# Products that hold TensorE's clock, earlier statistics and another layout of the work ahead of a recurrence

## What was changed

Products with the identity are put in front of named waits of TensorE: 16 at the start, 32 ahead of the stacks of keys, and 62 in the slots of the turns -2 and -1, where there was one per turn. The factors of tiles 6 to 15 are worked out before the first pair is prepared and no more during pairs 0 and 1, and `normal` of pairs 2 and 3 with its transposes stands earlier. Part of the statistics' operations goes from GpSimd to VectorE. For tile 0 alone the single-column chains (Möbius, and the middle of the logarithm) run on VectorE, with GpSimd keeping the powers ahead of them. The slots of tile 1's scores, exponentials and value products are other ones.

```diff
@@ -177,17 +177,22 @@
       47, 48, 49, 52, 52, 52, 53)
 FILL_1 = ()
 FILL_2 = ()
-EARLY_FILL = (25,)
+START_FILL = (8, 8)
+STACK_FILL = {(0, 1): 5, (1, 0): 5, (1, 1): 3, (2, 0): 3, (2, 1): 2, (3, 0): 1, (4, 0): 1, (5, 0): 1, (6, 0): 1, (7, 0): 7, (7, 1): 3}
+EARLY_FILL = {(-2, 53): 1, (-2, 56): 13, (-2, 57): 4, (-2, 58): 1, (-2, 61): 1, (-1, 0): 4, (-1, 4): 1, (-1, 5): 3,
+              (-1, 9): 1, (-1, 10): 3, (-1, 12): 2, (-1, 16): 1, (-1, 17): 2, (-1, 19): 1, (-1, 23): 1, (-1, 26): 1,
+              (-1, 39): 1, (-1, 47): 1, (-1, 49): 3, (-1, 50): 3, (-1, 51): 1, (-1, 52): 1, (-1, 54): 3, (-1, 57): 4,
+              (-1, 58): 1, (-1, 59): 4}
 TAIL = 42
 HEAVY = {Z_TURN, T2_TURN, *WO, *F1, *Y1_TURN, *F2, *O_TURN}
 
-FIRST_UNIT_AT = (4, 4, 4, 4, 5, 8, 12, 12, 18, 18, 18, 21, 21, 21, 21, 22, 22, 22, 24, 24, 24, 27, 29, 31, 32, 32, 32,
-                 32, 36, 37, 38, 40)
-FIRST_EXP_AT = (10, 10, 10, 10, 10, 10, 12, 18, 20, 22, 22, 22, 24, 24, 24, 28, 28, 28, 28, 28, 29, 29, 29, 34, 34,
-                35, 35, 35, 37, 37, 37, 43)
-FIRST_CHUNK_AT = (10, 14, 15, 15, 15, 15, 16, 16, 16, 16, 16, 16, 16, 17, 21, 21, 22, 22, 22, 24, 24, 24, 24, 24, 24,
-                  24, 24, 24, 31, 31, 31, 31, 31, 31, 31, 32, 32, 32, 33, 33, 35, 35, 37, 37, 37, 37, 37, 37, 38, 38,
-                  38, 38, 38, 38, 38, 40, 45, 46, 48, 48, 49, 57, 57, 57)
+FIRST_UNIT_AT = (4, 6, 6, 6, 6, 7, 9, 11, 12, 15, 15, 16, 17, 18, 19, 19, 20, 20, 21, 23, 24, 25, 26, 27, 28, 31, 35,
+                 35, 35, 38, 38, 40)
+FIRST_EXP_AT = (4, 4, 6, 9, 10, 10, 10, 12, 14, 16, 18, 19, 20, 21, 23, 23, 25, 25, 27, 27, 27, 29, 30, 31, 31, 32,
+                33, 33, 35, 39, 40, 42)
+FIRST_CHUNK_AT = (7, 13, 14, 15, 15, 15, 15, 16, 17, 17, 18, 19, 19, 19, 19, 19, 19, 20, 20, 20, 21, 24, 24, 24, 24,
+                  24, 24, 24, 26, 26, 26, 26, 27, 27, 27, 27, 30, 30, 32, 32, 34, 34, 36, 36, 36, 36, 36, 36, 43, 43,
+                  44, 45, 48, 48, 49, 52, 52, 52, 54, 54, 54, 54, 57, 57)
 FIRST_QUERY = {0: (*Q_PE, Q_BIAS), 1: (Q_SQUARE,), 2: (Q_SUM,), 3: (Q_FACTOR,), 9: Q_SCALE}
 STACK_1 = {0: (QT[0],), 1: (QT[1],), 4: (QE[1], QE_V[1])}
 STACK_2 = {14: (Q1[0],), 15: (Q1[1],), 16: (QR,), 17: (Q2,), 18: (Q3,), 58: (QT[0],), 60: (QE[0], QE[1])}
...
-                link(g.tensor_scalar(sc(12, n, o), sc(12, n, o), 1e-6, 0.0, ALU.add, ALU.max))
+            def log_b(part, mean, var, alpha, beta, n, o=0):
+
+                if part:
...
                 link(g.tensor_tensor(alpha, sc(14, n, o), sc(11, n, o), ALU.mult))
                 link(g.tensor_tensor(sc(15, n, o), alpha, mean, ALU.mult))
@@ -498,13 +496,14 @@
             def logs_a(part, o, n):
 
                 pool.wait_ge(s["st_v"], 2 * part + 1)
-                log_a(bna[:, o:o + n, 0], bna[:, o:o + n, 1], n, o)
-                g.tensor_copy(sc(16, n, o), sc(3, n, o)).then_inc(s["st_g"], 1)
+                power(sc(17, n, o), sc(1, n, o), 0, n)
+                g.tensor_scalar(sc(16, n, o), sc(17, n, o), EPS, MAXN, ALU.max, ALU.min).then_inc(s["st_g"], 1)
+                g.tensor_scalar(sc(2, n, o), sc(17, n, o), EPS, None, ALU.max).then_inc(s["st_g"], 1)
 
             def logs_b(part, o, n):
 
                 pool.wait_ge(s["st_n"], part + 1)
-                log_b(bna[:, o:o + n, 0], bna[:, o:o + n, 1], alpha_all[:, o:o + n], beta_all[:, o:o + n], n, o)\
+                log_b(part, bna[:, o:o + n, 0], bna[:, o:o + n, 1], alpha_all[:, o:o + n], beta_all[:, o:o + n], n, o)\
                     .then_inc(s["st_g"], 1)
 
             def clips(m):
@@ -538,7 +537,7 @@
...
                     clips(m + 1)
-                if m == 1:
+                if m == 0:
                     logs_b(1, FIRST, TILES - FIRST)
                 restart()
...
@@ -564,10 +563,14 @@
             pool.wait_ge(s["kev_v"], TILES)
             g.memset(hist[:], 0.0).then_inc(s["gmem"], 1)
 
-            def mobius(n_tanh, ss_w, dot, ss_x, p_out, q_out, tm_g, tm_a, i1):
+            def mobius_norm(ss_w, tm_g):
 
                 power(sc(20), ss_w, 0, 1)
                 g.tensor_scalar(sc(20), sc(20), EPS, None, ALU.max).then_inc(tm_g, 1)
+
+            def mobius(n_tanh, ss_w, dot, ss_x, p_out, q_out, tm_g, tm_a, i1):
+
+                mobius_norm(ss_w, tm_g)
                 pool.wait_ge(tm_g, i1)
                 then(g.tensor_tensor(sc(22), sc(20), halves[:, 2, 0:1], ALU.pow))
                 then(g.tensor_scalar(sc(25), dot, 2.0, None, ALU.mult))
@@ -584,23 +587,25 @@
                 then(g.tensor_tensor(p_out, sc(27), sc(29), ALU.mult))
                 return g.tensor_scalar(q_out, sc(30), sc(29), sc(23), ALU.mult, ALU.mult)
 
-            def log_first(mean, var):
-
-                link(g.tensor_scalar(sc(0), mean, mean, var, ALU.mult, ALU.add))
...
+
+                if i != 0:
+                    link(g.tensor_scalar(sc(0), mean, mean, var, ALU.mult, ALU.add))
+                    link(g.tensor_scalar(sc(1), sc(0), float(D), 0.0, ALU.mult, ALU.max))
...
 
-            def log_second(mean, var, alpha, beta):
-
-                link(g.tensor_tensor(sc(9), sc(8), sc(8), ALU.mult))
-                link(g.tensor_scalar(sc(10), sc(9), 0.2, 1.0 / 3.0, ALU.mult, ALU.add))
-                link(g.tensor_scalar(sc(10), sc(10), sc(9), 1.0, ALU.mult, ALU.add))
-                link(g.tensor_scalar(sc(10), sc(10), sc(8), sc(5), ALU.mult, ALU.add))
...
+                    link(g.tensor_scalar(sc(10), sc(9), 0.2, 1.0 / 3.0, ALU.mult, ALU.add))
+                    link(g.tensor_scalar(sc(10), sc(10), sc(9), 1.0, ALU.mult, ALU.add))
+                    link(g.tensor_scalar(sc(10), sc(10), sc(8), sc(5), ALU.mult, ALU.add))
+                    link(g.tensor_tensor(sc(11), sc(10), sc(13), ALU.mult))
+                    link(g.tensor_scalar(sc(12), sc(11), sc(11), var, ALU.mult, ALU.mult))
+                    link(g.tensor_scalar(sc(12), sc(12), 1e-6, 0.0, ALU.add, ALU.max))
                 power(sc(14), sc(12), 1, 1)
                 link(g.tensor_tensor(alpha, sc(14), sc(11), ALU.mult))
                 return g.tensor_scalar(beta, alpha, mean, -1.0, ALU.mult, ALU.mult)
@@ -613,7 +618,13 @@
                 if L == G_YO:
                     pool.wait_ge(s["yo2_a"], i1)
                     clip(scal[:, 32, 1:2], scal[:, 32, 0:1], scal[:, 32, 2:3]).then_inc(s["co_g"], 1)
-                if L == G_GATE:
+                if L == G_GATE and i == 0:
+                    pool.wait_ge(s["w2_a"], 1)
+                    mobius_norm(scal[:, 33, 0:1], s["tm_g"])
+                if L == G_GATE2 and i == 0:
+                    pool.wait_ge(s["w22_a"], 1)
+                    mobius_norm(scal[:, 33, 3:4], s["tm_g"])
+                if L == G_GATE and i != 0:
                     pool.wait_ge(s["w2_a"], i1)
                     pool.wait_ge(s["wx_v"], i1)
                     mobius(sc(21), scal[:, 33, 0:1], scal[:, 33, 1:2], scal[:, 33, 2:3],
...
@@ -760,8 +771,9 @@
                 stacked(m, 1, 0)
                 stacked(m, 0, 1)
                 stacked(m, 1, 1)
-                if m == 0:
-                    logs(1, FIRST, TILES - FIRST)
+                if m < 2:
+                    for e in range(2):
+                        normal(m + 2, e)
                 if m == 2:
                     for at in QE:
                         att(0, at)
...
                     for at in Q1:
                         att(0, at)
-                if m < 2:
-                    for e in range(2):
-                        normal(m + 2, e)
                 if m == PAIRS - 1:
                     for at in Q1:
...
@@ -801,8 +810,9 @@
                 normal(1, e)
             sums(0)
             modulated(1)
-            for e in range(2):
-                squares(0, e)
+            squares(0, 0)
+            logs(1, FIRST, TILES - FIRST)
+            squares(0, 1)
             norms(1)
             sums(1)
             def o_square(i):
@@ -991,18 +1001,35 @@
                 dve.wait_ge(s["bn0_v"], o + n)
                 for i in range(o, o + n):
                     ins = v.bn_aggr(bna[:, i, :], bns[:, i, :])
-                ins.then_inc(s["st_v"], 1)
+                link(ins)
+                mean, var = bna[:, o:o + n, 0], bna[:, o:o + n, 1]
+                link(v.tensor_tensor(sc(0, n, o), mean, mean, ALU.mult))
+                link(v.tensor_tensor(sc(0, n, o), sc(0, n, o), var, ALU.add))
+                v.tensor_scalar(sc(1, n, o), sc(0, n, o), float(D), 0.0, ALU.mult, ALU.max).then_inc(s["st_v"], 1)
 
             def logs_a(part, o, n):
 
-                dve.wait_ge(s["st_g"], 2 * part + 1)
+                dve.wait_ge(s["st_g"], 3 * part + 1)
                 guess(n, o).then_inc(s["st_v"], 1)
 
             def logs_b(part, o, n):
 
                 dve.wait_ge(s["st_a"], part + 1)
                 correct(n, 0, o)
-                correct(n, 1, o).then_inc(s["st_n"], 1)
+                dve.wait_ge(s["st_g"], 3 * part + 2)
+                if part:
+                    correct(n, 1, o).then_inc(s["st_n"], 1)
```

(136 more changed lines are left out.)

## What the kernel has to compute

```python
# x (2, 1024, 256), cond (2, 256); D = 256, H = 16 heads of 16, FF = 1024, all float32
# layer 0: a transformer block in hyperbolic space (norm(v) is clipped at 1e-7)
logmap0(x) = arctanh(clip(norm(x), 1e-7, 1 - 1e-5)) * x / norm(x)
expmap0(v) = tanh(norm(v)) * v / norm(v)
plin(x, w, b) = expmap0(logmap0(x) @ w + b)
sh_msa, sc_msa, g_msa, sh_mlp, sc_mlp, g_mlp = split(cond @ w_ada + b_ada, 6)
xm = expmap0(layer_norm(logmap0(x)) * (1 + sc_msa) + sh_msa)
q, k, v = to_heads(plin(xm, w_q, b_q)), ...          # 16 heads
attn = softmax(logmap0(q) @ logmap0(k).T / sqrt(16))
attn_out = plin(from_heads(expmap0(attn @ logmap0(v))), w_o, b_o)
x1 = mobius_add(x, expmap0(g_msa * logmap0(attn_out)))
xm = expmap0(layer_norm(logmap0(x1)) * (1 + sc_mlp) + sh_mlp)
ff = plin(plin(xm, w_f1, b_f1), w_f2, b_f2)
x = x + mobius_add(x1, expmap0(g_mlp * logmap0(ff)))
# layer 1: a recurrence over the 1024 positions, h0 = cond
h_t = tanh(x_t @ Wx + b + h_(t-1) @ Wh)
out = x + h
```

## The kernel as it stood

| | us |
|---|---|
| median of 3 runs | 1270.51 (1269.78 to 1275.68) |
| time of the profiled execution | 1265.94 |
| its span | 1263.8 |
| first and last tanh of the recurrence start | 204.9 and 1259.6 |
| TensorE busy | 1108.8 (88%) |
| ScalarE busy | 661.4 (52%) |
| VectorE busy | 608.0 (48%) |
| GpSimd busy | 410.0 (32%) |

### Its profile

One profiled execution on the slowest core, in us unless ns is written; L12 is line 12 of the kernel. 1 busy time (PEld: TensorE's weight loads), 2 busy tenths in 40 slices (PEclk: granted clock), 3 DMA queues, 4 the chain that ended last, 5 costly groups with the idle time before them and its releaser, 6 DMA issues.

```text
span 1263.8 us, 76132 instructions
## 1 busy us (share of the span) xinstructions
PE 1108.8 (88%) x34751; PEld 721.3 (57%) x34751; DVE 608.0 (48%) x2375; ACT 661.4 (52%) x2203; POOL 410.0 (32%) x1112
## 2 busy tenths in 40 slices
PE   5788798999899999899899999999989998988887
PEld 3366576565665656565656565656565666643333
DVE  4888314454545454444444454545453545444332
ACT  2588755565555555555555555656555555522211
POOL 5454323333242424242423232333233332323200
PEclk9989877999999999999999999999999999999999
DMA  7200000000000000000000000000000000000000
GB/s 188 84 2 3 6 4 12 4 17 5 10 11 11 11 11 11 10 11 11 11 6 16 6 16 4 17 4 17 4 17 4 13 9 10 11 9 10 5 9 6
DMA packets 16182, 19.73 MB, mean 16 GB/s; under 512 B 3570, under 2 KB 14962, under 8 KB 15860
## 3 DMA queue, kind: packets, MB, share of 16 engines
q1 hardware_dynamic: 14112, 13.64, 3.8%
q10 hardware_dynamic: 1748, 1.22, 0.4%
HBM read 10.66 MB, written 2.10 MB: 10 GB/s over the span
## 4 chain that ended last, share of the span: by engine, by line
PE 60%; DVE 17%; ACT 14%; issue 7%; POOL 2%; DMA 0%; DVEq 0%; SPq 0%; ACTq 0%; POOLq 0%
PE bank L1652 32%; DVE bank L1311 14%; ACT hist L926 9%; PE bank L1565 6%; PE bank L1583 6%; PE bank L1534 6%; PE bank L1384 2%; PE bank L1418 2%; PE bank L1390 1%; PE bank L1668 1%; PE bank L1641 1%; PE bank L1427 1%; ACT t1T L693 1%; ACT xp_buf L736 1%; ACT qT L839 1%
## 5 line engine op out<-in xcount | busy, mean ns | idle before, releaser
L1311 DVE STREAM_TRANSPOSE bank<-bank 128x64 f32<-128x64 f32 x1024 | 271.7, 265 | 554.0 <-PE bank L1652 549.4
L1652 PE MATMUL bank<-wh,hist 128*16 128x64 f32 x16384 | 431.9, 222 | 101.8 <-ACT hist L926 62.1
L926 ACT ACTIVATE hist<-bank 128x4 f32<-128x4 f32 x1024 | 178.9, 175 | 520.7 <-DVE bank L1311 519.8
L1652 PEld LDWEIGHTS bank<-wh,hist 128*16 128x16 f32 x16384 | 252.8, 96 | 340.3 <-ACT hist L926 323.4
L1583 PE MATMUL bank<-qT,kT 96*128 96x64 bf16 x3840 | 200.6, 197 | 13.3 <-ACT xp_buf L851 2.4
L851 ACT ACTIVATE xp_buf<-bank 128x512 f32<-128x512 f32 x320 | 189.4, 593 | 8.9 <-PE bank L1583 8.8
L1583 PEld LDWEIGHTS bank<-qT,kT 96*128 96x128 bf16 x3840 | 143.7, 100 | 74.1 <-ACT xp_buf L851 18.1
L1534 PE MATMUL bank<-wf,work 128*32 128x256 f32 x2048 | 157.1, 381 | 0.1
L1565 PE MATMUL bank<-xp_buf,vals 128*17 128x64 f32 x5120 | 140.6, 224 | 1.5 <-ACT xp_buf L851 1.2
L461 POOL TENSOR_TENSOR scal<-scal,halves 128x1 f32<-128x1 f32 (+2 forms) x180 | 106.1, 589 | 100.5 <-ACT work L870 45.5
L494 POOL TENSOR_TENSOR scal<-scal,tiny 128x1 f32<-128x1 f32 x80 | 15.3, 192 | 319.4 <-ACT work L905 138.2
(11 more groups left out here) (235 smaller groups left out, 1305.2 us busy)
## 6 DMA issues: line engine op xcount, KB each, us to landing
wf<-in_L_cond_w_f_dram SPq DMA_DIRECT2D x2, 1024.0 KB, 6.2
work<-in_x_dram SPq DMA_DIRECT2D x32, 64.0 KB, 2.2
work<-work SPq DMA_DIRECT2D x16, 128.0 KB, 2.0
out_dram<-work SPq DMA_DIRECT2D x64, 32.0 KB, 1.6
xp_buf<-in_x_dram SPq DMA_DIRECT2D x2, 640.0 KB, 13.7
wf<-in_L_cond_w_ada_dram SPq DMA_DIRECT2D x2, 512.0 KB
xp_buf<-in_x_dram SPq DMA_DIRECT2D x2, 384.0 KB, 5.2
wf<-in_L_cond_w_ada_dram ACTq DMA_DIRECT2D x2, 256.0 KB
```

Source lines behind the costliest of these rows:

```text
L926: a.activation(hist[:, :, ROWS * (t + 1):ROWS * (t + 1) + B], z[:, 64:128].rearrange("p (c r) -> p c r", c=2)[:, :, B * m:B * m + B], ACT. ...
L1311: v.transpose(z[:, 64:128], z[:, 0:64]).then_inc(s["tr_v"], 1)
L1652: mm = t_.matmul(z[32 * j:32 * j + ROWS, 0:64], hist[:, c, base:base + ROWS], wh[:, c, 64 * j:64 * j + 64], start=False, stop=(c == 1 and ...
```

## Forecast, written ahead of the run

Ahead of the recurrence, short waits between engines and, from about 150 us, TensorE at a lowered clock were the bound. Terms 6 + 6 + 4 - 1 = 15 us gave 1255.5 us from 1270.5; expected 1255, range 1242 to 1267 us.

## On the chip

Change in run time: -1.4%.

Right behind the prediction the changed kernel took 1250.74 us (4 runs, 1248.73 to 1253.52) against 1270.14 us (4 runs): a ratio of 0.9863, 95% interval 0.9824 to 0.9901. On a later chip, with more runs of both, it took 1252.87 us (6 runs) against 1265.68 us (23 runs), a ratio of 0.9882 (0.9846 to 0.9918). The ratio on record is not the quotient of the two medians (0.9899 here), and the two can differ by 2 us. The gain is 13 to 19 us; in the larger sample it is 12.8 us by the medians and 15 us by the ratio. Single executions of the kernel before lay anywhere from 1254 to 1276 us, so the four of the first comparison fix it badly. One execution among all, of the kernel with statistics and chains alone, took 1398.28 us in a slow state (granted clock 0.65) and is left out everywhere.

The account below looks back on a forecast made before the run.

Parts of the forecast that it names:

- The place: The gain lies ahead of the recurrence; its 1,024 steps at about 1.03 us, 1,055 us in all, should stay.
- The statistics: Ahead of the waiting projections: working out the factors of tiles 6 to 15 earlier removes most of 7.6 us; 6 us taken.
- The chains: Tile 0's single-column Möbius and logarithm links, on VectorE at some 0.2 us each, shorten its waits for GpSimd; 4 us.
- The clock: Between 160 and 210 us, some 40 us at a clock of 0.5 to 0.68 give 6 us back.
- The charge for the products: 110 added clock products fill waits but stand ahead in an in-order queue; costs 1 us.
- The way to the other side: Products don't raise the clock and delay work behind waits; tile 1's new slots miss their exponentials: 1278 us; slower 0.05.

## Looking back

### Why the prediction was right, and which terms of it were mis-sized

The forecast was 1255 us, 15.5 us under the kernel before; the gain measured was 19.4 us in the first comparison and 12.8 us with more runs. The main cause: the recurrence starts 15 to 16 us earlier (first step at 204.9 us before, 190.1 and 188.5 us in two traces of the changed kernel), and of that 9 to 10.5 us come from the 65.6 us between the copy of tile 0's attention output and the first step, which became 56.6 and 55.1 us, and 5.9 us from the preparation ahead of that copy. The recurrence itself gave nothing: 1054.7 us before, 1057.0 and 1061.7 us after.

**The place: right.** The prediction left the recurrence alone and put all of the gain ahead of it. The traces show just that.

**The statistics, 6 us forecast: the size was near, but it hangs on the products.** The forecast took most of the 7.6 us from GpSimd's clip to ScalarE's normalising. With the added products in both kernels, all that was changed on the statistics (their order, and operations that went to VectorE) brought the copy from 140.4 to 133.4 us, 7.0 us; slots and chains act behind the copy. Without the products it brought 3.5 us (139.3 to 135.8 us): the pairs were done 5.3 us earlier (last modulation at 105.3 and not 110.6 us), but behind them the clock stood at 0.66 from 120 to 130 us. The earlier order, which the forecast meant, shows as the smaller part of it. Put back alone, it moved the last normalisation from 53.8 to 59.6 us, the last modulation by 1.4 us and the copy by 3.1 us (136.5 against 133.4 us), and of these 1.7 us lie where the clock dipped to 0.85. Most of what it wins at the normalising is lost again: from 59 to 69 us the chain of the changed kernel runs along VectorE, which is busy for 8.9 of the 10 us from 60 to 70 us, and behind that the pairs repeat at 10.7 us (their modulations start at 72.71, 83.47, 94.21 and 104.95 us). What the operations on VectorE are worth by themselves no run shows.

**The chains, 4 us forecast: too small.** Back on GpSimd they cost 5.5 us between the copy and the first step (60.6 against 55.1 us); VectorE then waited 5.5 and 3.8 us for GpSimd's last link, as before the change. The forecast discounted the first Möbius chain as hidden behind other work. It was not: from the scaling of the output projection to the update took 9.1 us before, 7.0 us with the change and 9.3 us with the chains put back. By the same marks the second Möbius chain gave 1.5 us (9.9 to 8.4 us) and the logarithm 1.8 us (24.4 to 22.6 us).

**The clock, 6 us forecast: right on the kernel before, less on top of the rest.** With the products alone the clock was 1.00 from 160 to 180 us where it had been 0.50 and 0.67, and copy to first step fell from 65.6 to 59.5 us. The time fell by 5.8 us. But taking them out of the full change cost 2.0 us there (57.1 against 55.1 us) and 2.8 us ahead of the copy. From 60 to 70 us, where the clock had been 0.53, the products alone left it at 0.56, and statistics and chains without any product had 1.00. What the products win whatever stands beside them lies in the last 6 us ahead of the first step: 6.2 to 6.3 us in the three kernels without them, 4.2 to 4.4 us in every trace with them; the clock in the 10 us windows that hold their last stretch is 0.79 or less without them and 1.00 with them. The granted clock of whole executions parts the same kernels: 0.972 to 0.986 in 75 timed executions without the products, 0.988 to 0.997 in 52 with them. The forecast's reading that a stretch of products shrinks by up to a third was too low: 56 value products took 1.63 us at a clock of 0.50 and 0.91 us in the changed kernel at 1.00, 44% less.

By the Trainium skill ("TensorE: Matmul & The Clock Gate", Part 1) the low clock is the default and activity releases it, and this trace agrees: products of no use to the result lifted it from 0.50 to 1.00. The Terms table of that page of the Trainium skill sets the cost of low-clock time at that time times the missing share. From 140 to 204.9 us the kernel before missed 17.6 us of clock (0.80, 0.84, 0.50, 0.67, 1.00, 0.68 per 10 us, then 0.50 for 5 us), and an estimate by the Trainium skill's table would be 17.6 us. The products alone won 6.1 us there. The measurement decides. Of the chain that ended last from 140 to 205 us in the kernel before, TensorE's four main lines make up 59%, so a good part of the stretch could not shrink with the clock; the exponentials, 10% of it, take 0.60 us each at either clock.

**The overlap of chains and products: left out of the sum.** With statistics and chains alone, and no added product, the clock was 1.00 from 160 to 180 us, and copy to first step was already 58.7 us (the statistics are used ahead of the copy, so this is the chains' doing). Chains and products together make it 58.3 us, not the 52.6 us that 65.6 - 6.1 - 6.9 would give. The step that the sum lacked is this overlap of 5.7 us, and 5.6 us of it lie in one stage, the logarithm and the feed-forward part: 27.3 us before, 24.0 us with the products, 24.1 us with the chains, 26.4 us with both. Each alone brings the clock in that stage from 0.72 to 1.00, so the second has no low clock left to lift. That both together are slower than either goes with the old slots: VectorE waited 4.2 us for the tanh of the logarithm then, 1.7 us with the products alone and 2.8 us with the chains alone.

**The new slots, no term of their own in the forecast: 1.6 to 3.2 us.** They won 1.6 us without the products (58.7 to 57.1 us) and 3.2 us with them (58.3 to 55.1 us), and in the stage of the logarithm 2.5 and 3.8 us. With the old tables five exponentials of tile 1 stood in ScalarE's queue ahead of the one tanh that tile 0's logarithm needs, and VectorE waited 4.2 us for it; with the new ones it waited 0.7 us.

**The charge for the products, 1 us: about right on the kernel before.** There they set the copy 1.1 us later (140.4 against 139.3 us): with them in front of the stacks of keys a pair takes 10.7 us and not 10.6 us, and the last modulation starts 1.3 us later. In the changed kernel they are no charge there (without them the copy comes 2.8 us later), but they cost 1.0 us in the stage of the logarithm, 22.6 against 21.6 us.

**The way to the other side: did not happen.** The products raised the clock and the slots did not miss their exponentials.

In all, the sum lies nearer the truth than its terms. The overlap of 5.7 us that it left out was made up by things that it did not hold either: the slots (3.2 us), and statistics and products helping each other ahead of the copy, where they brought 3.5 us and -1.1 us alone but 4.4 to 5.9 us together. That is luck.

Open: the timed medians of the runs with a single part put back (1252.7 to 1254.9 us) are too close to each other for an order, as each interval is some 4 us either way. The order of the parts rests on one trace of each kernel (of the full change two, whose first steps differ by 1.6 us).

### What to carry to other kernels

The worth of two remedies for one stretch must not be added. Products that hold the clock and shorter links between the engines each brought 6 to 7 us behind the copy here, together 7.3 us; ahead of it products and statistics did the opposite and brought more together than their sum (3.5 and -1.1 us alone, 4.4 to 5.9 us together). Where a one-column operation of a serial chain shares an in-order engine with bulk work, count the bulk operations ahead of it: here it was five exponentials against three, and 3.2 us. And where executions scatter by more than the change is worth, time marks inside the trace, not the end: stages of one tile agreed within 0.1 us where whole executions differed by ten.

### What the hardware showed that was not expected

The recurrence, of the same instructions in every kernel but for what is laid beside it, was 1051.7 to 1062.1 us long from first to last tanh in the nine traces (1054.7 before; 1057.0 and 1061.7 in two executions of the changed kernel). This scatter is nearly as large as the gain. Short dips of the clock don't explain it: the changed kernel's longer one shows a clock of 0.98 in five stretches of about 100 us and its shorter in two, but the traces with 1062.1 us and with 1051.7 us have two such stretches each. The time of whole executions does go with their clock. Of the 23 of the kernel before on the later chip, the nine with a granted clock of 0.972 to 0.977 took 1268.8 to 1274.0 us and the six with 0.984 to 0.986 took 1260.1 to 1265.7 us. Which comes from which no run shows, and the cause of the scatter stays open.
